# The order of VectorE's work in the edge layer of a graph network, and where its edge splits and node-tile parts stand

## The diff under test

On VectorE a step was: message of chunk u-2, gate addition of chunk u, low half of chunk u, edge split of the group that begins two chunks ahead. It is now gate addition, message, low half, and the split of the group that begins three chunks ahead; ScalarE's half of that split is made four chunks ahead instead of three, and the first two groups are split before the loop. The additions into the sums and the parts of a node tile move to other steps; the addition of the residual and its variance fall a period later, so those of the last tile but one are made behind the loop. TensorE and VectorE get waits that keep the shared bank and tiles in order.

```diff
--- before.py
+++ after.py
@@ -596,7 +596,7 @@
                             act.wait_ge(msg_ready, u - 1)
                         act.activation(by_edge(4, u, ten), b2_bc[:, :].rearrange("p (o d) -> p o d", o=1).to_broadcast(
                             [P, width_of(u), D]), ACT.Copy).then_inc(core_seeded, 1)
-                    at = group_at(k, i, -3, 0)
+                    at = group_at(k, i, -4, 0)
                     if at and not (static(at[0]) and at[0] < 2):
                         split_hi(at[1], at[2])
                     if windows > 1 and (at := group_at(k, i, 2, GROUP - 1)):
@@ -607,12 +607,13 @@
                         with act.Fori(1 if static(g) and g == 0 else 0, STEPS) as w:
                             keep(g * STEPS + w, P)
                     if windows == 1:
-                        if (m := beat_at(k, beat, 6)) is not None:
+                        if (m := beat_at(k, beat, 9)) is not None:
                             act.wait_ge(sum1_added, QUAD * i)
                             stage_sums(m)
-                        if (m := beat_at(k, beat, 9)) is not None:
+                        if (m := beat_at(k, beat, PER + 1)) is not None:
                             deviation(m)
-                        if (m := beat_at(k, beat, PER + 1)) is not None:
+                        if (m := beat_at(k, beat, PER + 4)) is not None:
+                            act.wait_ge(sum1_turned, i)
                             norms(m)
 
                 ticks(act, tick)
@@ -864,8 +865,13 @@
                         with pe.Fori(1 if first else 0, STEPS) as w:
                             step(w)
                     if windows == 1 and (at := quad_at(k, i, 4)):
+                        if (m := beat_at(k, beat, PER + k)) is not None:
+                            if static(i) and i == QUADS and k > 4:
+                                pe.wait_ge(z_normed, m + 1)
+                            else:
+                                pe.wait_ge(fstats_ready[0], m + 1)
                         turn(at[0], at[1] * WIN)
-                    if windows == 1 and (m := beat_at(k, beat, 7)) is not None:
+                    if windows == 1 and (m := beat_at(k, beat, PER)) is not None:
                         turn_sums(m)
 
                 for b in range(2):
@@ -1128,10 +1134,12 @@
                                          in1=f_rstd[0:T, halves, :], op0=ALU.mult,
                                          op1=ALU.mult).then_inc(fshift_ready, 1)
 
-            def residual(beat):
+            def scale_by_gamma(beat):
 
                 dve.wait_ge(z_normed, beat + 1)
                 dve.tensor_tensor(f_z[0:T, :], f_z[0:T, :], gamma_bc[0:T, :], ALU.mult).then_inc(gammas_in, 1)
+
+            def add_residual(beat):
                 dve.wait_ge(gammas_in, beat + 1)
                 dve.tensor_tensor(f_z[0:T, :], f_z[0:T, :],
                                   f_xb[0:T, bass.ds(beat, 1), :].rearrange("p o d -> p (o d)"),
@@ -1153,6 +1161,8 @@
             def layer1(windows):
                 split_lo(0, 0, 0)
                 split_lo(0, 0, 1)
+                split_lo(1, 1, 0)
+                split_lo(1, 1, 1)
                 dve.wait_ge(sum1_begun, NT)
 
                 def spread(four, g, s, window):
@@ -1173,19 +1183,13 @@
                                       ALU.add).then_inc(sum1_added, 1)
 
                 def tick(k, i, beat):
-                    if at := chunk_at(k, i, 2):
-                        u, ten, it = at
+                    def weigh_messages(u, ten, it):
                         if ten == 0 and not (static(it) and it == 0):
                             dve.wait_ge(sum1_ready, it if windows == 1 else QUAD * STEPS * it)
                         dve.wait_ge(gate_ready, u + 1)
                         dve.wait_ge(core_ready, u + 1)
                         dve.tensor_tensor(msg[:, msg_slots(u, ten), :], rows[:, row_slots(u, ten)[1], D:2 * D],
                                           by_edge(4, u, ten), ALU.mult).then_inc(msg_ready, 1)
-                    if windows == 1 and (at := quad_at(k, i, 5)):
-                        bases[:] = bases_of(*at)
-                    added = [(at[0], four, bases[four]) for lag in (6, 5)
-                             if windows == 1 and (at := quad_at(k, i, lag))
-                             for four in range(2 * (lag - 5), min(at[1], 2 * (lag - 4)))]
                     if at := chunk_at(k, i, 0):
                         u, ten, it = at
                         at, slots = row_slots(u, ten)
@@ -1194,20 +1198,32 @@
                         dve.wait_ge(z_ready, u + 1)
                         gates = rows[:, slots, D:2 * D]
                         dve.tensor_tensor(gates, by_edge(2, u, ten), gates, ALU.add).then_inc(pre_ready, 1)
+                    if at := chunk_at(k, i, 2):
+                        weigh_messages(*at)
+                    if at := chunk_at(k, i, 0):
+                        u, ten, it = at
                         dve.wait_ge(hi_ready, u + 1)
                         half, wide = ten % 2, width_of(u) * P
                         dve.scalar_tensor_tensor(out=h_lo[:, half, :, 0:wide], in0=pre_turned(u, ten), scalar=0.0,
                                                  in1=h_hi[:, half, :, 0:wide].bitcast(F32), op0=ALU.max,
                                                  op1=ALU.subtract).then_inc(lo_ready, 1)
-                    if at := group_at(k, i, -2, 0):
+                    if at := group_at(k, i, -3, 0):
                         split_lo(at[0], at[1] % 2, 0)
                         split_lo(at[0], at[1] % 2, 1)
                     if windows == 1:
-                        if at := group_at(k, i, 2, 0):
+                        if at := group_at(k, i, 3, 0):
                             g, four, it = at
                             spread(four, g, it, None)
-                        for s, four, base in added:
-                            add(s, four, base, QUAD * s + four)
+                        early, late_two = (5, 6) if static(i) and i == QUADS else (7, 9)
+                        if at := quad_at(k, i, early):
+                            bases[:] = bases_of(*at)
+                            if (m := beat_at(k, beat, PER + k)) is not None:
+                                dve.wait_ge(z_normed, m + 1)
+                            for four in range(min(at[1], 2)):
+                                add(at[0], four, bases[four], QUAD * at[0] + four)
+                        if at := quad_at(k, i, late_two):
+                            for four in range(2, at[1]):
+                                add(at[0], four, bases[four], QUAD * at[0] + four)
                     elif at := group_at(k, i, 2, GROUP - 1):
                         g = at[0]
                         settle(dve)
@@ -1226,14 +1242,16 @@
                             step(w)
 
                     if windows == 1:
-                        if (m := beat_at(k, beat, 8)) is not None:
+                        if (m := beat_at(k, beat, 2 * PER + 1)) is not None:
+                            variance_of_residual(m)
+                        if (m := beat_at(k, beat, PER + 1)) is not None:
                             variance_of_sums(m)
-                        if (m := beat_at(k, beat, PER)) is not None:
+                        if (m := beat_at(k, beat, PER + 3)) is not None:
                             scale_and_shift(m)
-                        if (m := beat_at(k, beat, PER + 2)) is not None:
-                            residual(m)
-                        if (m := beat_at(k, beat, PER + 3)) is not None:
-                            variance_of_residual(m)
+                        if (m := beat_at(k, beat, PER + 5)) is not None:
+                            scale_by_gamma(m)
+                        if (m := beat_at(k, beat, 2 * PER)) is not None:
+                            add_residual(m)
 
                 ticks(dve, tick)
                 dve.wait_ge(sum1_added, G * windows)
@@ -1242,11 +1260,14 @@
                 def whole(beat):
                     variance_of_sums(beat)
                     scale_and_shift(beat)
-                    residual(beat)
+                    scale_by_gamma(beat)
+                    add_residual(beat)
                     variance_of_residual(beat)
 
                 dve.wait_ge(xb_in, 16 * NT)
                 if windows == 1:
+                    add_residual(NT - 2)
+                    variance_of_residual(NT - 2)
                     whole(NT - 1)
                 else:
                     whole(0)
```

## The program it belongs to

```python
ei = jnp.concatenate([x[src], edge_attr], axis=-1)        # 80000 x (256 + 64)
core = jnp.maximum(ei @ W1 + b1, 0.0) @ W2 + b2
gate = jax.nn.sigmoid(ei @ Wg + bg)
msg = gate * core
agg = jax.ops.segment_sum(msg, dst, num_segments=x.shape[0])
out = agg + x
mu = jnp.mean(out, axis=-1, keepdims=True)
var = jnp.var(out, axis=-1, keepdims=True)
out = (out - mu) * jax.lax.rsqrt(var + EPS) * gamma + beta
return _layernorm(x + out)                                # in the outer function
```

## Baseline

| | |
|---|---|
| time, median of 3 runs | 1914.11 us (1913.61 to 1914.72) |
| the profiled execution | 1911.64 us, span 1909.7 us |
| TensorE (PE) busy | 1561.4 us, 82% of the span |
| TensorE weight loads (PEld) | 1420.1 us, 74% |
| VectorE (DVE) | 1148.7 us, 60% |
| ScalarE (ACT) | 760.0 us, 40% |
| GpSimd (POOL) | 1213.3 us, 64% |

### Its profile

One profiled execution on the slowest core, in us unless ns is written; L12 is line 12 of the kernel. 1 busy time (PEld: TensorE's weight loads), 2 busy tenths in 40 slices (PEclk: granted clock), 3 DMA queues, 4 the chain that ended last, 5 costly groups with the idle time before them and its releaser, 6 DMA issues.

```text
span 1909.7 us, 38332 instructions
## 1 busy us (share of the span) xinstructions
PE 1561.4 (82%) x12004; PEld 1420.1 (74%) x12004; DVE 1148.7 (60%) x2503; ACT 760.0 (40%) x1307; POOL 1213.3 (64%) x1257
## 2 busy tenths in 40 slices
PE   4667677768567766769999999999999998999996
PEld 3656666656566665659898989988888888888886
DVE  5444344444434434437777777777777777777776
ACT  3000000000000000026565656666677667676675
POOL 7777777777777777726565655655555555555552
PEclk9788788798888788879999999999999999999998
DMA  5344344344344434447777777767677676776763
GB/s 161 105 117 116 111 118 120 110 116 119 106 118 119 114 111 117 123 117 216 210 216 208 215 213 205 214 195 198 185 200 198 188 197 189 197 201 190 198 192 94
DMA packets 155531, 307.35 MB, mean 161 GB/s; under 512 B 66257, under 2 KB 76702, under 8 KB 155458
## 3 DMA queue, kind: packets, MB, share of 16 engines
q0 software_dynamic: 80000, 245.84, 44.9%
q1 hardware_dynamic: 59032, 44.85, 9.8%
q10 hardware_dynamic: 16426, 15.82, 2.8%
HBM read 296.15 MB, written 10.24 MB: 160 GB/s over the span
## 4 chain that ended last, share of the span: by engine, by line
POOL 32%; issue 22%; PE 21%; DVE 14%; DMA 5%; ACT 3%; DVEq 2%; POOLq 0%; ACTq 0%; SPq 0%
POOL x_rows L402 31%; DVE edge_r L1107 4%; PE bank L775 4%; DMA rows<-node_table,src_slot 4%; DVE rows L1196 3%; PE bank L803 3%; DVE h_lo L1199 3%; PE bank L836 3%; PE bank L834 3%; PE bank L835 3%; PE bank L820 2%; POOL rows L417 2%; DVEq L1146 1%; PE bank L809 1%; PE bank L808 1%
## 5 line engine op out<-in xcount | busy, mean ns | idle before, releaser
L417 POOL DMA_INDIRECT rows<-node_table,src_slot x625 | 594.7, 952 | 474.2 <-DVE msg L1182 256.7
L402 POOL DMA_INDIRECT x_rows<-in_x,src_slot x625 | 615.7, 985 | 193.9 <-issue 189.5
L704 PE MATMUL bank<-whot,x_rows 128*128 128x128 f32 x2500 | 411.7, 337 | 246.4 <-DMA x_rows<-in_x,src_slot 231.8
L704 PEld LDWEIGHTS bank<-whot,x_rows 128*128 128x128 f32 x2500 | 389.5, 247 | 286.7 <-issue 175.2
L834 PE MATMUL bank<-w_hi,h_hi 128*128 128x256 f32 x1250 | 348.1, 279 | 1.0 <-ACT bank L597 1.0
L836 PE MATMUL bank<-w_hi,h_lo 128*128 128x256 f32 x1250 | 348.2, 279 | 0.0
L835 PE MATMUL bank<-w_lo,h_hi 128*128 128x256 f32 x1250 | 347.8, 278 | 0.0
L1182 DVE TENSOR_TENSOR msg<-rows,bank 128x512 f32<-128x512 f32 x313 | 214.3, 685 | 160.0 <-PE bank L775 100.4
L592 ACT ACTIVATE rows<-rows 128x512 f32<-128x512 f32 x313 | 197.7, 631 | 173.8 <-DVE rows L1196 171.0
L997 DVE TENSOR_TENSOR sumT<-sumT,bank 128x256 f32 x125 | 52.8, 422 | 347.2 <-PE bank L704 332.9
L583 ACT ACTIVATE h_hi<-bank 128x512 fp32r<-128x512 f32 x313 | 185.8, 593 | 182.7 <-PE bank L820 180.6
(11 more groups left out here) (99 smaller groups left out, 1920.3 us busy)
## 6 DMA issues: line engine op xcount, KB each, us to landing
edge_f<-in_edge_T SPq DMA_DIRECT2D x250, 160.0 KB
x_rows<-in_x,src_slot POOLq DMA_INDIRECT x625, 2.8
rows<-node_table,src_slot POOLq DMA_INDIRECT x625, 5.4
node_table<-table_s ACTq DMA_DIRECT2D x20, 250.0 KB
src_slot<-in_src SPq DMA_DIRECT2D x250, 2.5 KB, 1.8
xT_s<-in_xT ACTq DMA_DIRECT2D x20, 125.0 KB
x_beta_rows<-xb_s ACTq DMA_DIRECT2D x20, 125.0 KB
f_xb<-x_beta_rows SPq DMA_DIRECT2D x20, 125.0 KB
```

Of the source, the lines that this page charges most:

```text
L402: pool.indirect_dma_start(out=x_rows[:, q * GROUP + j, :], out_offset=None, in_=x, in_offset=bass.IndirectOffsetOnAxis(ap=src_slot[:, q, j ...
L417: pool.indirect_dma_start(out=rows[:, ten, :], out_offset=None, in_=h_table, in_offset=bass.IndirectOffsetOnAxis(ap=src_slot[:, q, j:j + 1 ...
L704: last = pe.matmul(bank[5 + slot][:, c * NB * WIN:(c + 1) * NB * WIN], x_rows[:, q * GROUP + j, c * P:(c + 1) * P], whot[:, slot, j, :, :] ...
```

## A guess before measuring

TensorE was taken to set the pace, so only its idle time could be won: 24 us without node tiles plus 17 us at node tiles, less some 5 us, made 36 us, or 1878 us, between 1860 and 1899.

## On the chip

Run time went down by 2.8%.

The changed kernel took 1860.57 us (median of 4 runs, 1855.69 to 1862.21) against 1913.86 us before: a ratio of 0.9718, with a 95% interval of 0.9697 to 0.9738. Some 53 us were won, where 36 were forecast. The profiled execution has a span of 1859.9 us.

A forecast was written before the change was run, and what follows sets the result against it.

The forecast's parts named there:

- TensorE sets the pace: Second layer: TensorE busy 193.09 of 200 us without node tiles, 182.18 with them, so only its idle time can be won.
- the split's wait goes nearly completely: Before a chunk's first edge product: of 60.5 us idle, 50.0 waited for VectorE's edge split; this should nearly vanish.
- Of each stall of about 1.9 us beside a node tile only 0.9 us would go: TensorE's wait around a table load: about 0.9 us goes once the split no longer stands in between.
- the rest stays, because the table loads stay: Remainder of the stall at a node tile: ScalarE's 1.28 us table load still delays the low half.
- the term of 17 us for the node tiles: Node tiles beside edges: some 1.9 us idle for each of 19, of which 0.9 us each is won, 17 us.
- only take VectorE's backlog out: Gate additions first and node parts spread only relieve VectorE in steps with a split; no size given.
- Two thirds of the idle time would be won without node tiles too: Layer without node tiles: idle share 3.5%, about 36 us over some 1050 us; two thirds won, 24 us.
- The strongest way to the other side: Messages behind gate additions free row buffers later: 53 us lost if a quarter of chunks wait, 1931 us; slower 0.08.
- A longer tail: End of the kernel: counted together with new waits on the low half, some 5 us lost for both.

## Looking back

### Why the forecast had the direction and missed the size

The main cause of the gain: before an edge-feature product, TensorE no longer waits for VectorE. Two things ended last there by turns, the split of the edge features and, close behind, the low half of the chunk two back. The change takes away both, the first by making the split a step earlier, the second by moving the node tile's parts and the additions into the sums, with their register loads, to other steps. The split early alone gave a ratio of 0.987 to the kernel before, the parts moved alone 0.9859, and both together, with the old order of messages and gate additions, 0.9632. The idle time before the weight loads of the edge products fell from 80.0 to 5.0 us. Against this stands a longer wait for gathered rows, 60.2 us before the weight loads of the row turns where it had been 31.8. The net of the two, 46.6 us, is nearly the whole difference of the profiled spans, 49.8 us.

Point by point:

- TensorE sets the pace and the split's wait goes nearly completely. For the split's wait this was so: 41.3 us of TensorE's waits from 1200 us on had been for the split, and none are left there. The line before:

```profile
PE bank L803 <- DVE edge_r L1107: 41.3, 38, 1.8
```

- Of each stall of about 1.9 us beside a node tile only 0.9 us would go, "the rest stays, because the table loads stay". This step failed: it is the term of 17 us for the node tiles that was mis-sized. In the kernel before, the weight loads of the edge products stood idle for 33.9 us within 5 us of the start of a Sqrt's table load, 19 times from 1200 us on. In the changed kernel none of these stalls is left, though each load still takes 1.28 us. From 1200 us on the same products take 640 us instead of 690: 50 us were won where the terms for this stretch (two thirds of an idle share of 3.5% of 690 us, 16 us, and the 17 us) made some 33. With the split moved alone, 13.6 of the 33.9 us did stay, 12.4 of them before the second product, whose bias ScalarE writes after the table loads. So for the split by itself the size was about right, though the rest moved to another place; what the forecast left out is that moving the node tile's parts takes these stalls away, with the parts moved alone too. The place of the load is little of that: with the Sqrt put a step later, away from the sum products under which the change hides it, the kernel with the old order took 1845.4 us, a ratio of 0.9668 against 0.9632, some 7 us and not clear of the intervals. On ScalarE the load is 1.28 us and the next operation follows in 0.02 us. The Trainium skill, "ScalarE: Activation LUTs", section "What ACT_TABLE_LOAD costs", gives about 1283 ns for a load, with which the trace agrees, and some 1380 ns of drain beside it, which these rows don't show.
- The node parts and the order "only take VectorE's backlog out". For the node parts the runs fit this, but it was given no term of its own, and it is as large as the split's: the kernel with the parts moved alone took 1881.5 us, with the split alone 1883.7 us. After the split alone, weight loads still waited 25.2 us for the low half; one of these waits came where VectorE stood idle for 1.09 us ahead of a gate addition, in the place of the register loads.
- Two thirds of the idle time would be won without node tiles too. This failed the other way: from 850 to 1200 us both kernels made the same 3042 products. The wait for the split went, and a wait for gathered rows took its place: weight loads waited 21.8 us for rows there, 9.8 us before (and 18.0 us with the old order, so it is not the order alone). Before and after:

```profile
PEld bank L820 <- DMA rows<-node_table,src_slot: 9.8, 13, 1.5
...
PEld bank L821 <- DMA rows<-node_table,src_slot: 21.8, 26, 2.1
```

With twice the row buffers the same stretch holds 3227 products, so the buffers had set its pace.

- The strongest way to the other side, messages behind gate additions free the row buffers later, was real, and priced too high: 53 us in the forecast, some 16 us measured, as the difference of the ratios 0.9718 with the new order and 0.9632 with the old. It came on top of a larger gain and so did not turn the sign. With 20 row buffers instead of 10 the two orders took 1818.2 and 1817.7 us: as far as the intervals tell, the whole cost ran through the buffers. That the gate addition waits for rows to land is at most a part of it: with that wait put ahead of the message, and the message still first, the kernel took 1845.3 us (1839.8 without). The Trainium skill, "Perfetto Trace Analysis", section "Optimization Strategy", reads the same gap repeated on the engine that should be saturated as a possible sign of too few buffers. Here that was so: TensorE's weight loads waited for rows 34 times between 1200 and 1830 us with 10 row buffers, 20.0 us in all, and not once with 20.
- A longer tail was counted with the waits on the low half, some 5 us for both. The tail grew little: from the start of the last second product to the end it was 16.5 us before (1893.2 to 1909.7) and 18.0 us after (1841.9 to 1859.9).

So the net is the split and the parts together, some 70 us (3.7% of 1910), less some 16 us for the order, which within the intervals makes the 53 us measured. That the forecast of 36 came so near is in part luck: the gain of the parts, which it left out, and the cost of the order, which it kept out of its sum, pull against each other. Two things stay open: how the gain of the parts divides between the node tile's operations and the additions with their register loads, which wait on each other and were not parted; and how much of the order's cost comes from the message's place behind the gate addition itself, beside the wait for landing rows.

### What to carry to other kernels

Where an engine waits by turns for two results of another engine, taking one away gives only a part, and some of it can come back as a wait elsewhere: the two parts here gave 1.3% and 1.4% alone and 3.7% together, and with the split alone 12.7 us stood before the second product, where both together leave 1.8. So read which wait stands second, and where, before sizing the first. An operation that frees a buffer of a gather shouldn't stand behind one that can do without haste, unless there are buffers to spare; doubling them took this kernel from 0.9718 to 0.9524. And one stall of the timeline tells what came first in it, not what each cause costs: once the other parts were moved, the place of the table load that began it was worth some 7 us, not clear of the intervals, where the stalls together had cost 33.9.

### What the runs showed that was not expected

- The stretch without node tiles looked bound by TensorE, at 337.73 of 350 us busy, and yet doubling the row buffers brought 6% more products into it (3227 against 3042). A busy share that counts the modelled ends of products near 0.28 us each, issued some 0.12 us apart, can hide short waits; the weight loads showed more room, with 316.87 us busy in this stretch and 332.72 with twice the buffers.
- With 20 row buffers the core's transfers moved 228 and 226 GB/s from 850 to 1200 us, with the new and the old order, where the kernels with 10 had 212 to 217. The plateau had looked like a limit of the transfers; it came from the buffers.
- The order that slows the kernel with an early split doesn't measurably slow it with a late one: 0.9814 with gate additions first and the split late, 0.9859 with the message first, with intervals that overlap.
